# A four-sequence decoder on one core: threshold search, weight casts, gate and layer norms placed anew

**Profile.** The page is one execution under the profiler, slowest core; times in us unless marked ns, Lnnn a source line. Parts: engine busy times, 40 slices in busy tenths (PEclk is TensorE's granted clock), DMA queues, the critical chain, the costliest instruction groups (busy, mean ns, idle before and its releaser), DMA issues.

```text
span 2044.0 us, 22151 instructions
## 1 busy us (share of the span) xinstructions
PE 1810.9 (89%) x7392; PEld 1300.7 (64%) x7392; DVE 1277.2 (62%) x2631; ACT 1058.8 (52%) x2190; POOL 682.2 (33%) x469
## 2 busy tenths in 40 slices
PE   8797888888879688999989888999989999999797
PEld 3343466666555566777755776777747877777576
DVE  4777487877775567777765667777765553343412
ACT  6786366657662445666642445666622254444221
POOL 2465345645542334234231223323402221212122
PEclk9898989999898899999999999999989999999899
DMA  6324554343442752332441433233243433332340
GB/s 243 124 93 155 206 196 149 124 170 120 183 185 85 257 201 103 139 144 89 169 201 66 186 141 144 98 139 139 89 200 123 170 120 143 124 124 83 124 146 40
DMA packets 36977, 293.05 MB, mean 143 GB/s; under 512 B 4464, under 2 KB 4848, under 8 KB 19968
## 3 DMA queue, kind: packets, MB, share of 16 engines
q1 hardware_dynamic: 36576, 290.55, 38.1%
q10 hardware_dynamic: 288, 1.10, 0.1%
HBM read 217.19 MB, written 74.45 MB: 143 GB/s over the span
## 4 chain that ended last, share of the span: by engine, by line
PE 52%; ACT 14%; DVE 14%; DVEq 6%; POOL 5%; DMA 4%; issue 4%; ACTq 1%; SPq 0%; POOLq 0%
PE ps L1256 10%; PE ps L1258 10%; PE ps L1257 10%; PE ps L1329 7%; PE ps L1297 5%; PE ps L1248 3%; PE ps L1237 3%; DVE wkv L962 2%; DVE qk L865 2%; ACT signs L655 2%; ACT sh L677 2%; ACT sh L678 2%; DMA ws<-in_wset 1%; ACT PrPT L686 1%; DMA qk<-in_W 1%
## 5 line engine op out<-in xcount | busy, mean ns | idle before, releaser
L1256 PE MATMUL ps<-xh,w 128*128 128x512 f32 x768 | 303.9, 396 | 5.6 <-ACT rc L793 2.7
L1258 PE MATMUL ps<-xh,w 128*128 128x512 f32 x768 | 299.9, 390 | 0.0
L1257 PE MATMUL ps<-xl,w 128*128 128x512 f32 x768 | 299.8, 390 | 0.0
L655 ACT ACTIVATE signs<-tk,cand,sgn 128x512 bf16<-128x512 f32 x248 | 199.7, 806 | 176.4 <-DVE cand L911 165.4
L496 POOL TENSOR_TENSOR sh<-sh,rope 128x512 f32<-128x512 f32 x128 | 172.6, 1350 | 352.0 <-ACT sh L678 351.4
L1329 PE MATMUL ps<-PrPT,Vg 128*128 128x512 f32 (+3 forms) x512 | 169.7, 478 | 73.2 <-ACT PrPT L690 71.7
L1256 PE MATMUL ps<-w,oh 128*128 128x512 f32 x448 | 184.7, 412 | 4.2 <-POOL ol L515 4.2
L871 DVE TENSOR_REDUCE nmax<-ps 128x1 f32<-128x128 f32 (+3 forms) x256 | 115.4, 486 | 103.7 <-PE ps L1299 98.7
L1329 PEld LDWEIGHTS ps<-PrPT,Vg 128*128 128x128 f32 x512 | 89.7, 207 | 141.6 <-issue 105.0
L510 POOL TENSOR_TENSOR ol<-of,oh 128x512 fp32r<-128x512 f32 x64 | 82.5, 1289 | 285.6 <-ACT oh L702 285.4
L1257 PE MATMUL ps<-w,oh 128*128 128x512 f32 x448 | 177.7, 397 | 0.0
(11 more groups left out here) (183 smaller groups left out, 3737.3 us busy)
## 6 DMA issues: line engine op xcount, KB each, us to landing
w<-w_scratch SPq DMA_DIRECT2D x72, 2048.0 KB, 7.9
w_scratch<-w SPq DMA_DIRECT2D x24, 2048.0 KB, 10.3
ws<-in_wset SPq DMA_DIRECT2D x48, 512.0 KB, 5.5
kvr_scratch<-h SPq DMA_DIRECT2D x48, 256.0 KB, 2.0
wkv<-kvr_scratch SPq DMA_DIRECT2D x16, 768.0 KB, 4.2
qk<-in_W SPq DMA_DIRECT2D x4, 1024.0 KB, 9.1
sim_scratch<-simst SPq DMA_DIRECT2D x4, 1024.0 KB, 4.9
wkv<-in_x SPq DMA_DIRECT2D x4, 1024.0 KB, 5.1
```

The source lines that it names most:

```text
L655: ins = A(signs[:, t - STRUCK, :], tk[:, t, :], ACT.Sign, bias=cand[:, t:t + 1].bitcast(F32), scale=sgn[:, t:t + 1], accum_out=cnt[:, t:t ...
L1256: mm(dst, ah, bh, start=start, stop=False, skip_group_check=True)
L1257: mm(dst, ah, bl, start=False, stop=False, skip_group_check=True)
L1258: ins = mm(dst, al, bh, start=False, stop=stop, skip_group_check=True)
```

**Starting point.**

- time, median of 3: 2048.25 us (2046.26 to 2049.39)
- profiled execution, its span: 2046.14 us, 2044.0 us
- busy: PE (TensorE) / VectorE / ScalarE / GpSimd: 1810.9 / 1277.2 / 1058.8 / 682.2 us
- Sign passes of `count`, 128x512 (line 655): x248, 806 ns each, 199.7 us
- idle of ScalarE before them, for VectorE's `cand`: 165.4 us
- reciprocal of the gate, 128x512 (line 962), opening: x4, 3353 ns each
- the adjacency's first VectorE work (line 979) in the chain that ended last: starts at 212.4 us
- the opening's products after it (line 1237): 220.6 to 244.7 us
- first transposes of the normed input (line 1271): start at 256.6 us

**Reference program.**

```python
x = layernorm(x + (sigmoid(rec @ Wr) * wkv(key @ Wk, value @ Wv)) @ Wo)   # wkv: a scan over the 512 tokens
sim = (ctx @ Wq.T) @ (ctx @ Wk.T).T * scale                  # 512 x 512 for each sequence
threshold = top_k(sim, 153)[..., -1:]                        # the 153rd largest of each row
A = sigmoid(sim) * (sim >= threshold)
x = layernorm(x + (1 - gamma) * x + gamma * (A + A.T) / 2)   # x2
n = layernorm(x2) * ln1_w + ln1_b                            # xn: a norm of a norm
h = x2 + attention(n)                                        # 16 heads of 128, causal, rotary
m = moe(layernorm(h) * ln2_w + ln2_b)                        # top 2 of 4 experts, GELU
x = layernorm(h + m)
```

**Change tried.** In the opening, sequence 0's threshold is found by strike-outs alone (four tiles of 20 rounds, no count and no decision), and the mixer's output product moves from after product 34 to after product 40. In the attention of sequence 0 the weight casts move behind the copies of the transposed probabilities (`pt_out`), and the counts behind the exponentials; in later sequences four counts a group stand before `ot_out`. Of the gate, the reciprocal (`inverse`) goes ahead of the fourth head's `normalise`, the rest follows it. The two successive norms take both factors from one variance in one GpSimd power. Wo is loaded ahead of the next sequence's x and similarities; the fourth tile of the mixer's output goes behind the transposes of the MoE's input. The decoder stays the same otherwise. The diff, cut:

```diff
-EXPS_AT = (11, 17, 23, 29)
-SPLITS_AT = {29: (0,), 31: (1,), 33: (2,), 35: (3,), 44: (4,), 45: (5,)}
-COUNT_AT, MIXER_OUT_AT, ADJACENCY_AT = 3, 34, 38
+EXPS_AT = (12, 21, 27, 33)
+SPLITS_AT = {29: (0,), 30: (1,), 32: (2,), 34: (3,), 44: (4,), 45: (5,)}
+MIXER_OUT_AT, ADJACENCY_AT = 40, 43
 
 HALVINGS = 32
-STRUCK = TC - 2
-STRIKES = ROUNDS * STRUCK
+STRUCK = (TC, TC - 2, TC - 2, TC - 2)
...
     if b == 0:
-        return ("start", "keys", 0, 1, 2, 3, "scaled", "weighted")
-    return ("start", "keys", 3, "scaled", "weighted")
+        return ("start", "keys", "queries", "scored0", "weighed0", "scored3", "again", "out")
+    return ("start", "weighed0", "weighed1", "weighed2", "weighed3", "out")
 
 
 def rounds(b, g):
 
     if b + 1 == B:
-        return 0, (0,) * GH, (0, 0, 0, 0, 0)
+        return 0, (0,) * GH, (0,) * GH, 0
     if b == 0:
-        return 1, (1, 1, 1, 1), (1, 1, 1, 1, 1)
-    return 1, (0, 1, 1, 1), (1 if g else 0, 0, 1, 1, 1 if g else 0)
+        return 1, (1, 1, 1, 0), (1, 1, 1, 2), 1
+    if g == 0:
+        return 1, (1, 1, 1, 0), (0, 0, 0, 1), 0
+    return 1, (1, 1, 1, 0), (1, 1, 1, 1), 1
...
-                if j + 2 in EXPS_AT:
-                    load_chain(EXPS_AT.index(j + 2))
+                if j in (9, 16, 23, 30):
+                    load_chain((9, 16, 23, 30).index(j))
                 if j == 28:
                     sp.wait_ge(s_sps, 6 * B - 4)
                     load_raw(0)
                     load_raw(1)
-                if j in (32, 34):
-                    load_raw(j // 2 - 14)
-                if j == 33:
-                    load_tail(0)
-                if j in (36, 37):
-                    load_raw(j - 32)
-                if j == 38:
+                if j in (30, 31):
+                    load_raw(j - 28)
+                if j in (34, 35):
+                    load_raw(j - 30)
+                if j == 36:
                     store_split(0)
                     store_split(1)
-                if j == 40:
+                if j == 37:
+                    load_tail(0)
+                if j == 42:
                     sp.wait_ge(s_tkdone, 1)
...
-                    load_tail(b + 1)
                     sp.wait_ge(s_S, 64 * b + 64)
                     sp.dma_start(Wo, dram["W"][3]).then_inc(s_Wo, 16)
+                    load_tail(b + 1)
...
                     if b > 0 and g == 0:
                         root(("out", b - 1))
-                    if b == 0:
-                        weight_lo(n0)
                     head_lo(4 * G, 0)
                     both_sines(2)
                     if more:
                         sum_products(4 * b + 4 + g)
+                    if b == 0:
+                        weight_lo(n0)
                     head_lo(4 * G + 1, 1)
                     both_sines(3)
+                    if b == 0:
+                        weight_lo(n0 + 1)
                     head_lo(4 * G + 2, 2)
                     if b == 0:
-                        weight_lo(n0 + 1)
-                        weight_lo(n0 + 2)
+                        weight_lo(n0 + 2, (0,))
                     head_lo(4 * G + 3, 3)
+                    if b == 0:
+                        weight_lo(n0 + 2, (1,))
                 root(("h", b))
                 if b == 0:
                     weight_lo(19)
                 for e in range(E):
                     hidden_lo(b, e)
+                    if more and e < 2:
+                        root((("x1", "x2")[e], b + 1))
                     if b == 0 and e < 2:
                         weight_lo(20 + 2 * e)
-                    if more and e < 3:
-                        root((("x1", "x2", "xn")[e], b + 1))
                     if b == 0 and e < 2:
                         weight_lo(21 + 2 * e)
...
-                if COUNT_AT <= j < COUNT_AT + HALVINGS:
-                    count(0)
...
+                    if "queries" in at:
+                        count(b + 1)
                     for hh in range(GH):
                         n = 4 * G + hh
-                        if hh in at:
+                        exps(n)
+                        if f"scored{hh}" in at:
                             count(b + 1)
-                        exps(n)
-                        if hh == 3 and "scaled" in at:
+                        if hh == 3 and "again" in at:
                             count(b + 1)
                         if hh == 0:
                             for t in range(TC):
                                     positive_part(4 * b + 4 + g)
                                 if more and t == 2:
                                     exponentials(4 * b + 4 + g)
-                            if b == 0:
-                                weight_hi(n0)
                         if 1 <= hh < 3:
                             swapped(G, g, hh + 1, 0)
                             swapped(G, g, hh + 1, 1)
-                        if b == 0 and hh == 3:
-                            weight_hi(n0 + 2)
                         pt_out(n)
+                        if b == 0 and hh > 0:
+                            weight_hi(n0 + hh - 1)
+                        if f"weighed{hh}" in at:
+                            count(b + 1)
                         ot_out(n, g, hh)
-                        if b == 0 and hh == 2:
-                            weight_hi(n0 + 1)
-                    if "weighted" in at:
+                    if "out" in at:
                         count(b + 1)
                     if b == 0:
                         act.wait_ge(s_O, 4 * G + 8)
                         nc.scalar.copy(oh[:, i, :], of[:, i % 2, :]).then_inc(s_hh, 1)
                     if more and e == E - 1:
                         normed(b + 1, 0, "ln1w", "ln1b")
+                    if b + 2 < B:
+                        for _ in range((0, 2, 3, 3)[e]):
+                            count(b + 2)
                     if b == 0 and e < 2:
                         weight_hi(20 + 2 * e)
...
-                v.tensor_scalar(var[:, :], mv[:, :, 1], EPS, None, ALU.add).then_inc(s_var, 1)
+                ins = v.tensor_scalar(var[:, 0, :], mv[:, :, 1], EPS, None, ALU.add)
+                if twice:
+                    ins = v.tensor_scalar(var[:, 1, :], mv[:, :, 1], 1.0 + EPS, EPS * EPS, ALU.mult, ALU.add)
+                ins.then_inc(s_var, 1)
 
...
+            def normed_twice(k):
+
+                dve.wait_ge(s_rstd, LN[("x2", k)])
+                for t in range(TC):
+                    v.tensor_scalar(xn[:, t, :], x2[:, t, :], mv[:, t, 0:1], rstd[:, 1, t:t + 1], ALU.subtract,
+                                    ALU.mult).then_inc(s_xn, 1)
+                for t in range(TC):
+                    v.tensor_scalar(x2[:, t, :], x2[:, t, :], mv[:, t, 0:1], rstd[:, 0, t:t + 1], ALU.subtract,
+                                    ALU.mult).then_inc(s_x2, 1)
...
             def threshold(k):
-                assert searched[k] == STRIKES and decided[k] == HALVINGS
-                v.drain()
+                assert searched[k] == ROUNDS * STRUCK[k]
+                v.drain()
+                if STRUCK[k] == TC:
+                    v.tensor_copy(thr[:, :], m8[:, :, KTH]).then_inc(s_tkdone, 1)
+                    return
+                assert decided[k] == HALVINGS
...
+            def inverse(q):
+                dve.wait_ge(s_pq, 2 * q + 1)
+                v.reciprocal(ee[:, E1S, :], ee[:, E2S, :])
...
+            search(0, 30)
...
-            search(0, 2)
-            for j in range(COUNT_AT, COUNT_AT + HALVINGS + 1):
-                if j > COUNT_AT:
-                    decide(0)
-                search(0, 2 if j < 10 else 1)
-                if j + 1 in EXPS_AT:
-                    exponents(EXPS_AT.index(j + 1))
-                if j - 1 in EXPS_AT:
-                    sums(EXPS_AT.index(j - 1))
-                if j - 3 in EXPS_AT:
-                    gated(EXPS_AT.index(j - 3))
-                if searched[0] == STRIKES - 1:
-                    break
-            while decided[0] < HALVINGS:
-                decide(0)
-            search(0, STRIKES - searched[0])
+            for c in range(C):
+                exponents(c)
+                search(0, 5)
+                sums(c)
+                search(0, 3)
+                inverse(c)
+                gated(c)
+                search(0, 2)
+            search(0, ROUNDS * TC - searched[0])
             threshold(0)
             residual(0, PJ)
             adjacency(0)
             layer_norm(("x1", 0), x1, x1)
             symmetric(0)
-            layer_norm(("x2", 0), x2, x2, s_x2)
-            layer_norm(("xn", 0), x2, xn, s_xn)
+            moments(x2, True)
+            normed_twice(0)
             dve.wait_ge(s_simo, 16 * B)
             split_normed(0, 0)
             for b in range(B):
                 k = b + 1
                 for g in range(NG):
                     G = b * NG + g
-                    START, BEFORE, AFTER = rounds(b, g)
+                    START, BEFORE, AFTER, BETWEEN = rounds(b, g)
```

(158 more changed lines are left out.)

38 lines of the change are left out of this document (3 added, 35 removed).

**Forecast.** The prediction took TensorE, idle 233 us, as the bound, with gains only from its waits: 2048 - 22 - 24 - 13 - 6 = 1983 us, put at 1985 for small new waits, range 1958 to 2016.

**Effect.** Change in run time: -3.4%.

The changed kernel takes 1977.91 us (median of 4 runs, 1975.01 to 1983.01) against 2047.82 us before (median of 4 as well): 69.9 us less, a ratio of 0.9664 with a 95% interval of 0.9646 to 0.9682. Of all the executions of this document one ran in a slower state (2993.76 us at a granted clock of 0.556, with the MoE's halving steps put back) and is left out of its median.

The account below looks back on a forecast made before the run.

Parts of the forecast that it names:

- 22 us from the opening: Opening: without counts and later products ahead of them, the first transposes move from 256.6 to about 235 us, a gain of 22 us.
- 24 from the attention of sequence 0: Attention of sequence 0: casts and counts ahead of the transposed probabilities' copies cause 32 us excess wait; moved behind, 24 us gained.
- 13 from the load of Wo: Between sequences: TensorE's three waits for Wo, 16.3 us, mostly go, a gain of 13 us.
- 6 from the MoE: Between sequences: an earlier threshold and root may take 6 us off the 25.4 us wait of the adjacency's transposes.
- the copies' wait: Opening: similarities wait 26.4 us for ScalarE's copies because counts queue ahead; without counts TensorE no longer waits there.
- VectorE as the new bound: Opening: 40 more rounds at 1.36 us, 55 us, carry VectorE's search and four scans to about 200 us.
- the start of the adjacency: Opening: the adjacency, which began at 212.4 us, begins near 201 once VectorE's search and scans end at about 200.
- strongest way to a slower kernel: 80 serial opening rounds run past 220 us and waiting counts hold back probabilities everywhere: 2060 us; chance of slower 0.05.
- The early place of the gate's reciprocal: The 3.35 us reciprocal ahead of the fourth head's normalise is covered by TensorE's output projection and gains nothing.

**Why the sum was right and most of its terms were not.**

The forecast was 1985 us, and the kernel took 1977.9. Its four terms were 22 us from the opening, 24 from the attention of sequence 0, 13 from the load of Wo and 6 from the MoE.

**The main cause.** The kernel is faster because ScalarE no longer holds work for TensorE behind the threshold's counts: in the opening they are gone, and in the MoE they no longer wait there for VectorE's candidates; besides, two waits between sequences are filled or gone. With the opening of before put back alone the kernel took 1996.6 us (18.7 more), with the MoE's halving steps of before 2006.0 us (28.1 more), with Wo's load and the fourth mixer tile in their old places 2001.9 us (24.0 more). Against that, the new order of sequence 0's attention costs: with all of it in the old order the kernel took 1964.3 us (13.6 less). The four together make 57.2 of the 69.9 us, if they add up. The rest was not run by itself: the new order in the attention of sequences 1 and 2, the single variance, the earlier threshold, and the bias and output norm moved to later heads.

**The opening: right in size, by two errors that cancel.** The prediction had the copies' wait end, VectorE as the new bound, and the first transposes of the normed input at about 235 us; they start at 236.4, and the opening of before put back costs 18.7 us. But it put the start of the adjacency near 201 us, from 212.4, with a round of the search at 1.36 us, the busy time of its two instructions. The chain that ended last shows about 1.6 us from one round to the next, and the adjacency no earlier than before:

```profile
191.94 0.69 DVE m L106
...
193.53 0.69 DVE m L106
...
212.14 1.58 DVE PrPT L999 x4
```

The gain comes from behind it. From there to the first transposes it took 44.2 us before, 24 of them the mixer's products in TensorE's order; the prediction had some 34, and it took 24.3, as fewer products are left and the chain stays on VectorE. The wait for the copies fell from 26.4 to 9.4 us, not to nothing. Which of the counts and the new places of the mixer's output and adjacency brings how much was not run.

**The attention of sequence 0: the step that failed.** The prediction read the 42.1 us that TensorE waits for the copies of the transposed probabilities, compared it with the 10 us of a later sequence, and took 24 us off for casts and counts behind those copies. The wait did fall, to 27.1 us, and yet the stretch grew from 356.5 to 377.4 us: 7.9 us more of idle TensorE, as waits for VectorE's results grew by more, and 13.0 us of longer matmuls at a mean granted clock of 0.89 instead of 0.93. The counts did it: with them and their decisions alone put back, the stretch took 353.6 us at a clock of 0.93, and the kernel 1960.2 us. In the new order VectorE decides behind the rotations of a head, so that ScalarE's next count, and the next head's swap behind it, wait for swap, GpSimd and VectorE in turn; deciding earlier alone gave 8.2 us. And five of eight counts stand in or ahead of the first head, three before; with two of them moved to the second and third heads the kernel gained 7.0 us. The prediction took casts and counts as one, and they are not: the copies' wait was made in good part by the work ahead of them other than counts (15.6 us with the counts alone in their old places, 38.6 with casts, rounds, gate and bias there too), but that is worth about 4 us of the kernel's time, and the casts put back alone gained 3.8 us, near the noise. A forecast from one engine's wait asked what is taken away ahead of it, and not what the work waits for where it is put, nor what the clock does.

The prediction's strongest way to a slower kernel, that waiting counts hold back the probabilities in all sequences, came true in sequence 0 only.

**Between sequences and in the later attentions: too little.** The term for Wo was 13 us. The waits for Wo (16.3 us) did end. With them went what the prediction had not counted: the wait for the split of the MoE's input, which the fourth tile's matmuls fill (9.8 us before, 3.5 after), and a lower clock behind the wait. From the mixer's output to the MoE the three stretches shrank by 16.3 us, 11.2 of them in TensorE's busy time at a clock of 1.00 instead of 0.90. The old load order and the old place of the fourth tile, put back together, cost 24.0 us; only 7.5 us of waits for Wo come back there. The attention of sequences 1 and 2 took 9.4 us less each. Beside the wait for Wo (5.8 and 5.6 us) the wait for the copies fell by some 5 us in each, and that for the normalised probabilities grew by some 2; the sum had no term for it, and no run puts it back alone.

**The MoE: mis-sized by a factor of more than four.** The prediction gave 6 us and named threshold, weight loads and casts. The stretches shrank by 15.2 and 12.1 us, and the halving steps alone are worth 28.1 us. ScalarE stood 33.3 us in the MoE of sequence 1 for candidates, with the GELU behind; ScalarE's idle time for candidates (165.4 us in the whole kernel, only 21.9 of them in the opening) was in the profile of before and was not followed to the MoE.

**What balanced.** By the stretches of the two traces the prediction had too much by 44.9 us in sequence 0's attention and by 1.8 in the opening; too little by 21.3 in the MoE, by 22.1 in the attention of sequences 1 and 2 and the stretches between sequences together, and by 1.1 elsewhere. That the total came within 7.1 us is luck, and no sign that the terms held. The early place of the gate's reciprocal, which it took to gain nothing, was not run by itself.

**What to carry to other kernels.**

In an engine that works in program order, a step that waits for another engine's answer is dear by what stands behind it: put it where its answer is already there, and put the answering step ahead of, not behind, work of its own engine that the first engine also feeds. Spread such steps; the first head of a group, where copies, scan and swaps meet, has the least room. Before moving work out of one wait, read what it will wait for in its new place, and which engine it will meet there. Read TensorE's busy time and clock of a stretch beside its waits: longer matmuls show in no wait.

**What the runs showed of the hardware that was not expected.**

VectorE's normalisation, a product of a tile with one factor a row from and to the on-chip memory, got longer while GpSimd ran the subtraction of a weight half. The timelines of both engines after the change, in sequence 0 (start, us):

```profile
400.06 2.95 DVE L894 TENSOR_SCALAR PrPT<-PrPT,rinv 128x128 f32<-128x128 f32 x2 [0.43 <-issue]
...
403.16 2.58 DVE L894 TENSOR_SCALAR PrPT<-PrPT,rinv 128x384 f32<-128x384 f32 x2
```

```profile
398.09 4.77 POOL L506 TENSOR_TENSOR w<-ws,w 128x1024 fp32r<-128x1024 f32 x2
402.82 1.31 POOL L512 TENSOR_TENSOR ol<-of,oh 128x512 fp32r<-128x512 f32 x1
```

At the same place in the trace of before the pairs took 0.55 and 0.81 us with no GpSimd instruction beside them:

```profile
404.12 0.55 DVE L879 TENSOR_SCALAR PrPT<-PrPT,rinv 128x128 f32<-128x128 f32 x2
404.82 0.81 DVE L879 TENSOR_SCALAR PrPT<-PrPT,rinv 128x384 f32<-128x384 f32 x2
```

Here the first pair ends at 403.01 us, just behind GpSimd's two subtractions at 402.86. The second, 2.58 us long, lies beside another GpSimd subtraction and the products behind it. The mean over 64 went from 481 to 665 ns, and to 417 with the casts in their old places; it stayed at 665 with the counts alone put back. The median is 420 ns before and after, and the longest went from 1600 to 2502: a few instructions pay for all of it.

The Trainium skill says of this, in "SBUF — State Buffer", section "Who interferes with whom", that VectorE and GpSimd share one pair of ports as an exclusive lock, that `tensor_scalar` can take it in its two-port modes, and that whichever issues first keeps it for the whole instruction; the trace agrees in what it shows, the first pair's 2.95 us against 0.55 and its end just behind GpSimd's.
